# Cross-attention and low-rank FFN on 8 cores: singular values moved from U into V, U's two parts made on GpSimd, new orders

## The chip, the cores and the metric

The kernel runs on the 8 cores of one Trainium2 chip. Each core takes 4 of the 32 sequences and runs the same program on its own data, with no exchange between cores. The metric is the device time in microseconds of the slowest core.

## The reference, cut to what matters

```python
def block(x, ctx):                                   # x, ctx: (32, 64, 512)
    # linear cross-attention, 8 heads of 64, channels = 64, positions n = 512
    q = softmax(heads(Wq @ layernorm(x)), over=d) * 64 ** -0.5
    k = softmax(heads(Wk @ ctx), over=n)
    o = Wo @ ((k @ heads(Wv @ ctx).T).T @ q) + bo
    x = x + o / max(norm(o, over=channels), 1e-12) * g * 8
    # FFN: one 512 x 512 matrix, built from its factors
    W = (U_top * relu(S_top * alpha + beta)) @ Vh_top + (U_tail * S_tail) @ Vh_tail \
        + (U_tail_r * S_tail_r * relu(D)) @ R @ Vh_tail_r
    return x + layernorm(x) @ W.T + bias
```

Written with all 512 ranks, W is U diag(s) V, where the first 64 values of s come out of relu(S_top * alpha + beta), plus a product of rank 4. The kernel takes the mean of V's rows off V, so that the mean in the second layernorm drops out.

## The kernel before

**Tiling.** A core's 4 sequences are 2 pairs; a pair's 2 x 64 channels fill the 128 partitions. Keys go in 16 units of 128 x 512 (`k_...0` to `k_...15`), queries likewise (`q_...0` to `q_...15`). U and V lie in 4 tiles each of 128 ranks x 512.

**Five programs, five orders.** Each engine runs one list of steps: `TENSOR_ORDER`, `SCALAR_ORDER`, `VECTOR_ORDER` and `POOL_ORDER` (lines 58 to 103) are written out, SyncE issues 14 loads at the start and 3 stores at the end. A step `name3` is the call of the function `name` with 3. An engine never goes past a step that waits, so the lists settle what is queued behind what. The engines meet at semaphores alone.

**Keys.** `k_logit` (L416) writes two banks `ps_kl`; VectorE takes the negated maximum (`k_maximum`, L753), ScalarE the exponent (`k_exponent`, L630), TensorE turns it (`k_turn`, L427) and ScalarE copies it out (`k_copy`, L636). `m_product` (L441) multiplies with the context, `g_product` (L452) folds in Wv and Wo, `g_normal` and GpSimd's `g_bias` finish it.

**Queries.** `q_logit` (L469), `q_maximum` (L762), then for the first 4 units `q_shift` on TensorE and for the rest `q_subtract` on VectorE (L768); `q_exponent` on ScalarE, `q_total` (L773) and `q_inverse` (L777) on VectorE, `q_norm` on GpSimd (L352), `q_turn` on TensorE (L489, L493), `q_copy` on ScalarE. `q_norm` v waits for `q_turn` v-2, and `q_subtract` v for `q_norm` v-3, since their buffers are shared.

**W.** The product runs in fp32r with each factor split into a high part (rounded to fp32r) and a low part (what the rounding left). `v_sum` (L677) and `v_centre` (L682) take the mean off V on ScalarE, `v_high` (L686) makes V_hi there, `v_low` (L358) V_lo on GpSimd. `u_high` (L701) scales U by the singular values and rounds it on ScalarE, `u_low` (L817) makes U_lo on VectorE by a multiply and a subtraction. `rank_...` steps make the term of rank 4; `rank_left` is its first product, `rank_split` its copy out of `ps_kl[0]`. `w_product` n is 3 matmuls (L559) of output block n // 4 and rank tile n % 4; the fourth of a block adds the rank-4 term (L562). Block 0 (`w_product0` to `3`) waits tile by tile:

```python
if i == 0:
    pe.wait_ge(v_lo_ok[r], 1)
    pe.wait_ge(u_lo_ok, r + 1)
```

From block 2 on a block waits for `w_low` of two blocks before, as `ps_kl` has two banks. `w_high` and `w_low` split W again.

**Tail.** `o_all` and `o_part` apply G to the turned queries, then `o_copy`, `o_turn`, `o_square`, `ssq_total`, `ssq_clamp`, `norm_pow` (GpSimd, L365), `o_gain`, `residual`, `x1_turn`, `x1_stats`, `x1_high` and `x1_low`. `ffn_all` and `ffn_half` (L567) multiply with W. `y_sum` (L953) adds; each of its three is followed by a store (L332, L335), and the end waits for all three.

The singular values: `singular` 0, 1, 2 (L805, L809, L813) work on one column of `cols_sb` in place.

## Time and profile before

| | us |
|---|---|
| median of 3 runs | 88.29 (88.25 to 90.18) |
| the profiled execution, its own time | 88.03 |
| its span on the slowest core (core 6) | 86.5 |
| spans of the 8 cores | 85.1 to 86.5 |
| granted TensorE clock, mean of each core | 0.997 to 1.000 of 2.4 GHz |
| TensorE / VectorE / ScalarE / GpSimd busy | 76.9 / 68.8 / 56.6 / 35.2 |

The span runs from the first to the last instruction of the core; 1.5 us of the execution lie around it. A matmul's end is modelled, so that a row can run some tenths beyond the start of the next; how long a group of matmuls really took is read from start to start.

### The profile page before, as it was taken

To read this page: it belongs to the slowest core of one execution; us is meant where nothing else is said; L and a number is where in the kernel's file an instruction comes from. 1 tells how busy PE (TensorE), PEld (TensorE's weight loads), DVE (VectorE), ACT (ScalarE), POOL (GpSimd) and SP (SyncE) were. 2 spreads that over 40 slices of the span, in tenths; PEclk is the share of its full clock that TensorE was granted. 3 is DMA by queue.
4 is the path that set the end of the run, shared out by engine and by line. 5 is a ranking of instruction groups with operands and counts; after the bars stand their busy time and mean duration, and the time that the engine had idled before them with its cause. 6 is when DMAs were issued, how large, how long until landed. Compare 5 with 4: busy or idle time off the path is not lost.

```text
span 86.5 us, 2027 instructions; the slowest of 8 cores (85.1 to 86.5 us)
## 1 busy us (share of the span) xinstructions
PE 76.9 (89%) x565; PEld 46.3 (54%) x565; DVE 68.8 (80%) x153; ACT 56.6 (65%) x126; POOL 35.2 (41%) x40
## 2 busy tenths in 40 slices
...
GB/s 7 139 67 234 384 320 311 227 330 326 224 42 0 0 0 0 8 0 0 0 0 0 8 4 4 4 0 0 0 0 0 8 0 0 0 0 0 31 99 124
DMA packets 2531, 6.27 MB, mean 72 GB/s; under 512 B 276, under 2 KB 916, under 8 KB 2264
## 3 DMA queue, kind: packets, MB, share of 16 engines
...
q14 instruction: 6, 0.05, 0.2%
...
## 4 chain that ended last, share of the span: by engine, by line
PE 59%; DVE 12%; issue 9%; DMA 8%; ACT 4%; POOL 2%; SPq 1%; DVEq 1%; ACTq 0%; POOLq 0%
PE ps_kl L559 12%; DMA x_pair<-first 8%; PE ps_q L469 7%; PE ps_mo L499 6%; PE ps_kl L416 6%; PE ps_qt L489 5%; PE ps_kt L427 5%; PE ps_mo L441 4%; DVE U_lo L817 3%; PE ps_q L567 3%; PE ps_kt L493 2%; ACT VO L646 2%; DVE sum_q L773 1%; ACT ek L630 1%; PE ps_qt L499 1%
## 5 line engine op out<-in xcount | busy, mean ns | idle before, releaser
L352 POOL TENSOR_TENSOR qn<-eq,rec_q 128x512 f32<-128x512 f32 x16 | 16.6, 1042 | 23.1 <-DVE rec_q L777 20.7
L630 ACT ACTIVATE ek<-ps_kl,neg_max_k 128x512 f32<-128x512 f32 x16 | 10.9, 689 | 5.6 <-DVE neg_max_k L753 5.6
L753 DVE TENSOR_REDUCE neg_max_k<-ps_kl 128x1 f32<-128x512 f32 x16 | 10.3, 679 | 4.9 <-PE ps_kl L416 4.9
L773 DVE TENSOR_REDUCE sum_q<-eq 128x8 f32<-128x512 f32 x16 | 10.7, 678 | 1.9 <-ACT eq L658 1.6
L636 ACT ACTIVATE ekT<-ps_kt 128x512 f32<-128x512 f32 x16 | 9.6, 602 | 2.0 <-PE ps_kt L427 1.9
L427 PEld LDWEIGHTS ps_kt<-ident,ek 64*128 64x128 f32 x128 | 5.8, 138 | 8.3 <-issue 8.3
L416 PE MATMUL ps_kl<-c_in,wk_sb 64*128 64x512 f32 x32 | 9.5, 668 | 0.8 <-ACT ek L630 0.6
L661 ACT ACTIVATE eq<-eq 128x512 f32<-128x512 f32 x12 | 7.3, 633 | 4.0 <-DVE eq L768 4.0
L469 PE MATMUL ps_q<-wq_sb,x_nrm 64*128 64x512 f32 x32 | 8.8, 624 | 1.1 <-DVE x_nrm L748 0.6
L427 PE MATMUL ps_kt<-ident,ek 64*128 64x64 f32 x128 | 7.2, 230 | 1.5 <-ACT ek L630 0.7
L762 DVE TENSOR_REDUCE neg_max_f<-ps_q 128x8 f32<-128x512 f32 x12 | 7.8, 672 | 0.0
L768 DVE TENSOR_TENSOR eq<-ps_q,neg_max_f 128x512 f32<-128x512 f32 x12 | 7.8, 680 | 0.0
L559 PE MATMUL ps_kl<-U_hi,V_hi 128*128 128x512 f32 x16 | 6.7, 420 | 1.0 <-DVE U_lo L817 1.0
L441 PE MATMUL ps_mo<-ekT,ctxT 128*64 128x512 f32 x32 | 7.5, 601 | 0.0
L358 POOL TENSOR_TENSOR V_lo<-v_sb,V_hi 128x512 fp32r<-128x512 f32 x4 | 5.5, 1392 | 3.4 <-ACT V_hi L686 3.4
L614 PE MATMUL ps_kt<-U_hi 128*128 128x512 f32 x12 | 4.9, 570 | 1.9 <-DVE U_hi L956 1.9
L559 PE MATMUL ps_kl<-U_lo,V_hi 128*128 128x512 f32 x16 | 6.3, 392 | 0.0
L559 PE MATMUL ps_kl<-U_hi,V_lo 128*128 128x512 f32 x16 | 6.2, 390 | 0.0
L670 ACT ACTIVATE qT<-ps_kt 128x512 f32<-128x512 f32 x7 | 4.1, 591 | 2.9 <-PE ps_kt L493 2.9
L489 PEld LDWEIGHTS ps_qt<-ident,qn 128*128 128x128 f32 x36 | 3.8, 140 | 4.2 <-issue 4.0
L489 PE MATMUL ps_qt<-ident,qn 128*128 128x128 f32 x36 | 5.9, 286 | 0.1
L365 POOL TENSOR_TENSOR rnorm<-ssq_c,minus_half 128x2 f32<-128x2 f32 (+2 forms) x4 | 4.3, 1088 | 3.8 <-DVE ssq_c L884 3.8
...
## 6 DMA issues: line engine op xcount, KB each, us to landing
...
u_sb<-u_t SPq DMA_DIRECT2D x1, 1024.0 KB, 16.3
...
c_in<-first SPq DMA_DIRECT2D x1, 256.0 KB, 3.8
x_pair<-first SPq DMA_DIRECT2D x1, 256.0 KB, 6.9
wq_sb<-first SPq DMA_DIRECT2D x1, 256.0 KB, 7.0
```

The costliest lines, as they stand in the source:

```text
L352: pool.tensor_tensor(qn[v % 2][:], eq[v % 3][:], rec_q[:, v, :].unsqueeze(2).to_broadcast([P, HEADS, DH]), ALU.mult).then_inc(q_norm, 1)
L416: last = pe.matmul(ps_kl[b][:], wk_sb[rows_of(b), at], c_in[rows_of(b), p, :], start=True, stop=True)
L427: last = pe.transpose(ps_kt[:, h, j * C:(j + 1) * C], ek[k % 4][r, j * P:(j + 1) * P], ident[r, r])
L441: last = pe.matmul(ps_mo[b * C:(b + 1) * C, :], ctxT[:, 2 * p + b, j, :], ekT[2 * p + b][:, j, :], start=(j == 0), stop=(j == CHUNKS - 1))
L469: last = pe.matmul(ps_q[b][:], x_nrm[rows_of(b), p, at], wq_sb[rows_of(b), :], start=True, stop=True)
L489: last = pe.transpose(ps_qt[:, t * P:(t + 1) * P], qn[v % 2][:, 2 * t:2 * t + 2, :], ident[:])
L559: pe.matmul(ps[:], a[:, r, i * P:(i + 1) * P], b[:, r, :], start=(r == 0 and a is V_hi and b is U_hi), stop=False)
L630: act.activation(ek[k % 4][:], ps_kl[k % 2][:], ACT.Exp, bias=neg_max_k[:, k:k + 1], accum_out=sum_k[:, b // 2, t, b % 2:b % 2 + 1]).then_ ...
L636: act.activation(ekT[b][:, :, t * P:(t + 1) * P].rearrange("p j (h i) -> p j h i", h=2), ps_kt[:, :, 0:BANK // 2].rearrange("p h (j i) -> ...
L753: dve.tensor_reduce(neg_max_k[:, k:k + 1], ps_kl[k % 2][:], AX.X, ALU.max, negate=True).then_inc(k_max, 1)
L762: dve.tensor_reduce(maxima[:], heads(ps_q[v % 2][:]), AX.X, ALU.max, negate=True).then_inc(q_max, 1)
L773: dve.tensor_reduce(sum_q[:, v, :], eq[v % 3][:], AX.X, ALU.add).then_inc(q_sum, 1)
```

## The change

V takes the singular values: `v_centre` now scales each of V's rows by s as it takes the mean off, and `v_sum` scales by -s/512, which stands in a new tile `s_mean`, made by a fourth step `singular3`. U is then split as it lands: `u_high` is a copy into fp32r on GpSimd, `u_low` a subtraction on GpSimd. ScalarE has 4 steps less, VectorE 4 less and one small one more, GpSimd 8 more. The four orders are new throughout; in TensorE's no step is added or taken away.

```diff
+            def u_high(r):
+                pool.wait_ge(u_in, 16)
+                pool.tensor_copy(U_hi[:, r, :], u_sb[:, r, :]).then_inc(u_hi_ok, 1)
+            def u_low(r):
+                pool.wait_ge(u_hi_ok, r + 1)
+                pool.tensor_tensor(U_lo[:, r, :], u_sb[:, r, :], U_hi[:, r, :], ALU.subtract).then_inc(u_lo_ok, 1)
...
             def v_sum(r):
+                if r == 0:
+                    act.wait_ge(s_ok, 4)
                 act.wait_ge(v_in, 16)
-                act.activation(x1b[0][:], v_sb[:, r, :], ACT.Copy, scale=-1.0 / N,
+                act.activation(x1b[0][:], v_sb[:, r, :], ACT.Identity, scale=s_mean[:, r:r + 1],
                                accum_out=v_mean[:, r:r + 1]).then_inc(v_mean_ok, 1)
             def v_centre(r):
-                act.activation(v_sb[:, r, :], v_sb[:, r, :], ACT.Identity, bias=v_mean[:, r:r + 1]).then_inc(v_cen_ok, 1)
+                act.activation(v_sb[:, r, :], v_sb[:, r, :], ACT.Identity, bias=v_mean[:, r:r + 1],
+                               scale=cols_sb[:, COL_S + r:COL_S + r + 1]).then_inc(v_cen_ok, 1)
...
-            def u_high(r):
-                if r == 0:
-                    act.wait_ge(s_ok, 3)
-                    act.wait_ge(u_in, 16)
-                act.activation(U_hi[:, r, :], u_sb[:, r, :], ACT.Identity, scale=cols_sb[:, COL_S + r:COL_S + r + 1]).then_inc(u_hi_ok, 1)
...
+                elif i == 3:
+                    dve.wait_ge(s_ok, 3)
+                    dve.tensor_scalar(s_mean[:], cols_sb[:, COL_S:COL_S + R_TILES], -1.0 / N, None, ALU.mult).then_inc(s_ok, 1)
...
-            def u_low(r):
-                dve.wait_ge(u_hi_ok, r + 1)
-                dve.scalar_tensor_tensor(out=U_lo[:, r, :], in0=u_sb[:, r, :], scalar=cols_sb[:, COL_S + r:COL_S + r + 1],
-                                         in1=U_hi[:, r, :], op0=ALU.mult, op1=ALU.subtract).then_inc(u_lo_ok, 1)
...
 TENSOR_ORDER = ordered("""
-    warm_up0 k_logit0 warm_up1 k_turn0 k_logit1 k_turn1 q_logit0 vo_product0 k_turn2 q_shift0 k_logit2 q_shift1
+    warm_up0 k_logit0 warm_up1 k_turn0 k_logit1 k_turn1 vo_product0 q_logit0 k_turn2 k_logit2 q_shift0 q_shift1
```

VectorE ahead of and in W, before (`U_lo` is `u_low`, `rb_r` is `rank_split`, `eq` is `q_subtract`):

```order
L768 TENSOR_TENSOR eq<-ps_q,neg_max_f 128x512 x2
L773 TENSOR_REDUCE sum_q<-eq 128x8
L817 SCALAR_TENSOR_TENSOR U_lo<-u_sb,cols_sb,U_hi 128x512
L854 SCALAR_TENSOR_TENSOR vr_r<-r_sb,vr_mean,vr_r 4x512
L777 RECIPROCAL rec_q<-sum_q 128x8
L865 TENSOR_TENSOR rb_r<-ps_kl,rb_r 4x512
L762 TENSOR_REDUCE neg_max_f<-ps_q 128x8
L817 SCALAR_TENSOR_TENSOR U_lo<-u_sb,cols_sb,U_hi 128x512 x3
L878 TENSOR_REDUCE ssq<-o_sq 128x8
L773 TENSOR_REDUCE sum_q<-eq 128x8
L884 TENSOR_SCALAR ssq_c<-ssq 128x8
L944 TENSOR_TENSOR W_lo<-ps_kl,W_hi 128x512
```

and in the changed kernel:

```order
L778 TENSOR_REDUCE sum_q<-eq 128x8 x2
L782 RECIPROCAL rec_q<-sum_q 128x8 x2
L857 SCALAR_TENSOR_TENSOR vr_r<-r_sb,vr_mean,vr_r 4x512
L767 TENSOR_REDUCE neg_max_f<-ps_q 128x8 x2
L773 TENSOR_TENSOR eq<-ps_q,neg_max_f 128x512 x2
L865 CAST rb_r<-ps_kl 68x512
L868 TENSOR_TENSOR rb_r<-ps_kl,rb_r 4x512
L767 TENSOR_REDUCE neg_max_f<-ps_q 128x8
L778 TENSOR_REDUCE sum_q<-eq 128x8 x2
L767 TENSOR_REDUCE neg_max_f<-ps_q 128x8
L782 RECIPROCAL rec_q<-sum_q 128x8
L792 TENSOR_TENSOR G_sb<-ps_mo,rec_k 128x512
```

Four instructions of 128 x 512 are gone from the row, the one into `vr_r` stands ahead of the subtractions, and the one into `G_sb` has come up.

GpSimd from the second `rstd` to `rnorm` (`qn` is `q_norm`, `V_lo` is `v_low`), before:

```order
L345 TENSOR_TENSOR rstd<-var,minus_half 128x1
L352 TENSOR_TENSOR qn<-eq,rec_q 128x512 x4
L384 TENSOR_TENSOR G_sb<-G_sb,bo_row 128x512
L352 TENSOR_TENSOR qn<-eq,rec_q 128x512
L358 TENSOR_TENSOR V_lo<-v_sb,V_hi 128x512
L352 TENSOR_TENSOR qn<-eq,rec_q 128x512 x2
L358 TENSOR_TENSOR V_lo<-v_sb,V_hi 128x512
L352 TENSOR_TENSOR qn<-eq,rec_q 128x512
L358 TENSOR_TENSOR V_lo<-v_sb,V_hi 128x512 x2
L365 TENSOR_TENSOR rnorm<-ssq_c,minus_half 128x8
```

and in the changed kernel, from `qn` 7 on (five of the eight new instructions stand ahead of this piece):

```order
L351 TENSOR_TENSOR qn<-eq,rec_q 128x512
L393 TENSOR_TENSOR G_sb<-G_sb,bo_row 128x512
L367 TENSOR_TENSOR U_lo<-u_sb,U_hi 128x512
L351 TENSOR_TENSOR qn<-eq,rec_q 128x512 x2
L367 TENSOR_TENSOR U_lo<-u_sb,U_hi 128x512 x2
L351 TENSOR_TENSOR qn<-eq,rec_q 128x512 x2
L357 TENSOR_TENSOR V_lo<-v_sb,V_hi 128x512 x4
L351 TENSOR_TENSOR qn<-eq,rec_q 128x512
L393 TENSOR_TENSOR G_sb<-G_sb,bo_row 128x512
L351 TENSOR_TENSOR qn<-eq,rec_q 128x512
L374 TENSOR_TENSOR rnorm<-ssq_c,minus_half 128x8
L381 TENSOR_TENSOR x1T<-o_g,xT 128x512
```

Three subtractions for U stand among the `qn`, and the four for V, which were spread among the `qn` before, stand in one piece between `qn` 11 and `qn` 12.

VectorE at the end, before, from the last `residual` steps on (`ek` is `y_sum`):

```order
L904 SCALAR_TENSOR_TENSOR qT<-qT,rnorm,xT 128x64 x4
L953 SCALAR_TENSOR_TENSOR ek<-ps_kl,rstd,x1b 128x512
L913 BN_STATS st<-ps_qt 128x6
L913 BN_STATS st<-ps_kt 128x6
L933 TENSOR_TENSOR x1T_lo<-qT,x1T_hi 128x128 x2
L924 BN_AGGR mv<-st 128x2
L919 TENSOR_TENSOR x1b<-ps_mo,bias_bc 128x256
L928 TENSOR_SCALAR var<-mv 128x1
L919 TENSOR_TENSOR x1b<-ps_qt,bias_bc 128x128
L919 TENSOR_TENSOR x1b<-ps_kt,bias_bc 128x128
L953 SCALAR_TENSOR_TENSOR ek<-ps_q,rstd,x1b 128x256 x2
```

and in the changed kernel, from `var` of the first pair on:

```order
L931 TENSOR_SCALAR var<-mv 128x1
L936 TENSOR_TENSOR x1T_lo<-qT,x1T_hi 128x128
L916 BN_STATS st<-ps_mo 128x6 x2
L916 BN_STATS st<-ps_qt 128x6
L916 BN_STATS st<-ps_kt 128x6
L922 TENSOR_TENSOR x1b<-ps_qt,bias_bc 128x128
L927 BN_AGGR mv<-st 128x2
L936 TENSOR_TENSOR x1T_lo<-qT,x1T_hi 128x128
L931 TENSOR_SCALAR var<-mv 128x1
L956 SCALAR_TENSOR_TENSOR ek<-ps_kl,rstd,x1b 128x512
L922 TENSOR_TENSOR x1b<-ps_kt,bias_bc 128x128
L956 SCALAR_TENSOR_TENSOR ek<-ps_q,rstd,x1b 128x256 x2
```

The first `y_sum` (128 x 512), which came right behind the last `residual`, now has ten small instructions in front of it, and one, into `x1b`, between it and the other two.

## Rows read from the trace of the kernel before

**Rows 1.** Page, busy times; windows view (PE PEld DVE ACT POOL) of 20:56
```profile
PE 76.9 (89%) x565; PEld 46.3 (54%) x565; DVE 68.8 (80%) x153; ACT 56.6 (65%) x126; POOL 35.2 (41%) x40
...
20.00:56.00 36.00, 35.18 (x277) 17.76 (x275) 34.57 (x74) 35.40 (x80) 16.34 (x16) 1.00 0.09 31
```

**Rows 2.** Windows view, same columns, W blocks 0 and 1
```profile
56.06:60.59 4.53, 3.56 (x13) 2.34 (x14) 4.53 (x6) 2.49 (x5) 2.13 (x2) 1.00 0.00 0
...
60.59:63.56 2.97, 2.97 (x15) 2.45 (x14) 2.03 (x8) 0.60 (x1) 2.60 (x2) 1.00 0.00 0
```

**Rows 3.** Timeline of PE (start, us, instruction, idle before), W block 0
```profile
57.19 0.47 PE L559 MATMUL ps_kl<-U_hi,V_hi 128*128 128x512 f32 x1 [0.19 <-DVE U_lo L817]
...
58.89 0.48 PE L559 MATMUL ps_kl<-U_hi,V_hi 128*128 128x512 f32 x1 [0.77 <-DVE U_lo L817]
```

**Rows 4.** Chain that ended last (start, us, what), in W block 0
```profile
56.97 1.79 DVE U_lo L817
```

**Rows 5.** Lines view, GpSimd; tile view of U_lo (ns min/median/max)
```profile
L352 POOL TENSOR_TENSOR qn<-eq,rec_q 128x512 f32<-128x512 f32 x16 | 16.6, 1042 | 23.1 <-DVE rec_q L777 20.7
...
L398 POOL MEMSET VO<- 128x1024 f32 x1 | 1.0, 951 | 0.0
...
L817 DVE SCALAR_TENSOR_TENSOR U_lo<-u_sb,cols_sb,U_hi x4: 739/1149/1774, 52.3 to 58.7; 128x512 fp32r<-128x512 f32 x4
```

**Rows 6.** Timelines of DVE (first two) and POOL (last two)
```profile
46.83 1.15 DVE L837 TENSOR_TENSOR R_r<-r_sb,R_r 4x68 fp32r<-4x68 f32 x1
...
55.48 3.92 DVE L817 SCALAR_TENSOR_TENSOR U_lo<-u_sb,cols_sb,U_hi 128x512 fp32r<-128x512 f32 x3
...
46.62 1.27 POOL L358 TENSOR_TENSOR V_lo<-v_sb,V_hi 128x512 fp32r<-128x512 f32 x1 [3.41 <-ACT V_hi L686]
...
55.22 2.98 POOL L358 TENSOR_TENSOR V_lo<-v_sb,V_hi 128x512 fp32r<-128x512 f32 x2
```

**Rows 7.** Lines view, ScalarE's V steps; timeline of PE, last key turn
```profile
L682 ACT ACTIVATE v_sb<-v_sb,v_mean 128x512 f32<-128x512 f32 x4 | 2.8, 721 | 0.0
...
L686 ACT ACTIVATE V_hi<-v_sb 128x512 fp32r<-128x512 f32 x4 | 2.5, 623 | 0.0
...
47.24 0.46 PE L427 MATMUL ps_kt<-ident,ek 64*128 64x64 f32 x8
```

**Rows 8.** The front: timeline of PE, landing of loads, timeline of DVE
```profile
12.15 1.13 PE L469 MATMUL ps_q<-wq_sb,x_nrm 64*128 64x512 f32 x4 [0.61 <-DVE x_nrm L748]
...
14.11 0.46 PE L427 MATMUL ps_kt<-ident,ek 64*128 64x64 f32 x8
...
vo_sb<-vo_w SPq DMA_DIRECT2D x1, 256.0 KB, 7.2
...
cols_sb<-cols SPq DMA_DIRECT2D x1, 67.0 KB, 7.1
...
10.18 0.18 DVE L740 BATCH_NORM_AGGREGATE mv<-st 128x2 f32<-128x6 f32 x1
...
10.48 0.15 DVE L744 TENSOR_SCALAR var<-mv 128x1 f32<-128x1 f32 x1
```

**Rows 9.** The tail: PE, DVE, SP timelines, landing of stores, windows view
```profile
76.56 0.48 PE L567 MATMUL ps_kl<-W_hi,x1T_hi 128*128 128x512 f32 x1
...
79.92 0.48 DVE L904 SCALAR_TENSOR_TENSOR qT<-qT,rnorm,xT 128x64 f32<-128x64 f32 x2 [0.27 <-POOL rnorm L365]
...
80.32 0.74 DVE L953 SCALAR_TENSOR_TENSOR ek<-ps_kl,rstd,x1b 128x512 f32<-128x512 f32 x1
...
84.01 0.83 SPq L335 DMA_DIRECT2D out<-ek  x2
...
out<-ek SPq DMA_DIRECT2D x1, 256.0 KB, 3.9
...
out<-ek SPq DMA_DIRECT2D x2, 128.0 KB, 1.8
...
82.00:83.00 1.00, 1.00 (x10) 0.97 (x9) 0.95 (x6) 0.00 (x0) 0.34 (x1) 1.00 0.68 256
```

More of the change, by code:

```diff
@@ new lines @@
+    singular2 singular3 q_maximum0 q_maximum1 k_maximum4 k_maximum5 q_total0 q_total1 q_inverse0 q_inverse1
+    q_maximum2 q_maximum3 x_stats1 k_maximum6 q_total2 k_maximum7 x_moments1 q_total3 q_inverse2 x_variance1
+    q_maximum4 q_maximum5 q_subtract4 q_subtract5 rank_scale0 k_maximum8 k_maximum9 q_total4 q_inverse3 q_maximum6
+    q_inverse4 k_inverse0 q_maximum7 q_subtract6 x_normal1 q_subtract7 k_maximum10 k_maximum11 offset0 rank_scale1
+    q_total5 q_total6 q_inverse5 q_inverse6 q_total7 q_maximum8 q_maximum9 k_maximum12 q_inverse7 q_subtract8
```

72 lines of the change are left out of this document (34 added, 38 removed).

## The prediction

> **What bounds the kernel now.** I read four views in this order: the busy times, the windows, TensorE's timeline with the chain that ended last, and the timelines of VectorE and GpSimd. From 20 to 56 us three engines are full at once: TensorE is busy for 35.2 of 36 us, ScalarE for 35.4, VectorE for 34.6, GpSimd for only 16.3 [rows 1]. TensorE's matmuls follow each other without gaps there, so I take TensorE to set the pace, with two others hardly behind it. The one place where it clearly loses time is W's first block: 4.53 us, where the next block, with the same 13 matmuls, takes 2.97 [rows 2]. Both gaps in it were ended by U_lo [rows 3], and the chain of waits runs through VectorE's last U_lo into TensorE [rows 4]. From start to start the block loses 4.53 - 2.97 = 1.56 us; the 0.96 us of idle in rows 3 are less, as modelled ends run over. Behind W, TensorE is busy almost to its end, so what W gains can reach the last product.
>
> **The change, part by part.**
>
> *U_lo leaves VectorE.* Four instructions between 739 and 1774 ns [rows 5], the last three 3.92 us together [rows 6]: 4.7 us. They are what block 0 waits for last. GpSimd's new subtractions should cost what its V_lo costs alone, 1.27 us [rows 6], and the order puts all four ahead of `q_norm10`, some 7 us before W. The wait for U_lo goes: -1.5 us (0.06 is left for the start of a group).
>
> *What is late next: V_lo.* All four V_lo now stand in one piece on GpSimd, and three `v_centre` and three `v_high` in a piece on ScalarE behind the last key copy. I count from the end of the last key turn, 47.24 + 0.4 us [rows 7]; before, W began at 56.06 [rows 2], 8.4 us later, and the steps between are the same but for `q_turn8`, now ahead of that turn, so about 7.8. On ScalarE: key copy 0.5, three centres (0.72 each by the row, 0.62 from start to start as instructions overlap), a query copy 0.5, V_hi 0 another 0.6 [rows 7]: V_hi 0 is there 3.5 us after the turn. V_lo 0 is there at 4.8, V_lo 2 at 7.3 (1.27 each). V_hi 3 waits for the fourth sum, the copy of M behind TensorE's second `m_product`, a query copy and the fourth centre, and comes about 0.5 us before W starts; V_lo 3 then ends 0.8 us after that start. `w_product3` asks for it 9 matmuls later, 9 x 2.97 / 13 = 2.1 us [rows 2]. It fits with 1.3 us to spare: 0.
>
> *U_hi leaves ScalarE.* Four activations of about 0.6 us from start to start. Since I take TensorE to set the pace, I count nothing; they pay for the V steps that come later.
>
> *The copies on GpSimd.* The trace has no such copy on GpSimd. Below, half of the memset of 128 x 1024, 951 / 2 = 0.48 us [rows 5]; above, a subtraction with two full inputs, 1.27 [rows 6]. I take 0.8, nearer to `q_norm`'s 1.04 [rows 5], which reads more. GpSimd then has 4 x 0.8 + 4 x 1.27 = 8.3 us more (7.0 to 10.2 by the ends), in a stretch in which it is idle for 36 - 16.3 = 19.7 [rows 1]. That is hidden as long as each `q_norm` comes before its `q_turn`; the closest I find is `q_norm5`, behind two copies, with about 1 us to spare even at 1.27. TensorE's order makes that room: `q_turn3` now stands behind four `m_product`. Cost 0, at the dear end 0.5.
>
> *VectorE held by GpSimd.* This speaks against the change. The subtraction into R_r, of 4 x 68, takes 1.15 us and ends when GpSimd's V_lo has ended; three U_lo take 3.92 us where one alone takes 0.74, and two V_lo 2.98 instead of 2.54 [rows 5, 6]. So an instruction of VectorE with two inputs in SBUF stands still while GpSimd has one of 128 x 512 under way. The Trainium skill states it as a lock (SBUF — State Buffer, "SBUF: two separate sides"): VectorE and GpSimd share one pair of ports, whoever starts first keeps it for the whole instruction, and the other one is blocked. The trace agrees, with those 1.15 us. In this change the collisions of U_lo with V_lo vanish, but VectorE's ten small steps between 23 and 49 us (rank terms, offset, second x_nrm) meet a GpSimd that is busy for 16.3 + 8.3 = 24.6 of 36 us. At half an instruction, 0.6 us, for some four more of them that is 2.5 us on VectorE. Its results are due 1 to 2.7 us before TensorE uses them, and VectorE's own waits take up a part. Between 0 and 1.5 I take 0.3, nearer to none, as each single hold is shorter than the lead.
>
> *The front.* Before, TensorE idles 0.61 us, starts `q_logit0` at 12.15, then does `vo_product` until 14.11 [rows 8]. Now `vo_product` (0.9 us) comes first, from 11.54 to 12.45; its weights, issued fifth at about 3.4 us, land 7.2 us later, at 10.6 [rows 8]. The next key turn moves from 14.11 to 13.5, -0.6. Against that, four dependent `singular` steps stand ahead of `q_maximum0`, 0.3 us each from start to start as two such steps are [rows 8], 1.0 us or so with 0.4 of it hidden; their constants land at 11.0, in time. Between -0.6 and +0.3 I take -0.3.
>
> *The tail.* No product is added. But the first `y_sum`, done at 81.06 (80.32 + 0.74) before, now stands at VectorE's end. The last `residual` ended 3.8 us after the first FFN product, 80.4 against 76.56 [rows 9]; ten small instructions of 0.2 us or so stand between it and `y_sum` now, so this ends at 3.8 + 2.0 + 0.75, some 6.6 us after that product instead of 4.5. Its store takes 3.9 us to land, the halves 1.8 each [rows 9]. It would land at 10.5; the last landing was at 84.4 + 1.8 = 86.2 before, which is 9.7. That gives back 0.8. As its bytes moved within 82 to 83 us [rows 9], it may land sooner; between 0 and 0.8 I take 0.3.
>
> The sum: -1.5 - 0.3 + 0.3 + 0.3 = -1.2 us. For the profiled execution that is 88.03 - 1.2 = 86.8, with a span of 85.3. That execution lies 0.26 under the median of the runs shown, so I put the time at 86.9.
>
> **Rivals.**
>
> *B, the holds eat the gain.* For it: the rows of the holds, and GpSimd half as busy again. `rank_left` then waits for the rank-4 factor, or `q_logit5` for `q_subtract9`, where I find 1.5 and 1.1 us of room. Against it: VectorE has lost 4.7 us. At 1.2 us more than my 0.3: 88.1.
>
> *C, slower: the stores one after another.* The first store now goes out at most a microsecond ahead of the halves. If they are served in a row, the last lands at 6.6 + 3.9 + 2 x 1.8 = 14.1 instead of 9.7, and 4.4 + 0.3 - 0.3 - 1.5 - 0.3 = +2.6: 90.8. It turns the sign once it delays the last landing by more than 1.5 us. Against it: the halves were issued 0.4 us apart and each landed after 1.8 [rows 9], so they overlapped.
>
> *D, more is gained.* No hold, nothing lost at the stores, all 0.6 at the front: 88.03 - 1.5 - 0.6 = 85.9. For it: ScalarE has less to do in the stretch in which it is full [rows 1].
>
> *E, V_lo takes U_lo's place.* `q_norm11` stands ahead of V_lo; by my count it ends 0.5 us before V_hi 0. Up to 1.8 us late it costs nothing, and each further microsecond costs one. With VectorE 3 us late from holds: +1.2, 88.0.
>
> **How the numbers follow.** My forecast 0.45 (86.1 to 87.6), B 0.2, E 0.12, D 0.15, C 0.05, something else 0.03. The range, 85.7 to 88.9, leaves out C and the ends of B and D. A measurement tells about 2% from no change, here 86.5 and 90.1 us. Below 86.5 lie D, 0.3 of my forecast and a little more: 0.31. Above 90.1 lie C and the far end of B: 0.07. Within: 0.62.
>
> **What would show it.** Right: W's first block takes about 3.0 us, and no U_lo ends an idle time of TensorE; V_lo 3 ends before `w_product3`; GpSimd's subtraction takes 1.27 and its copy 0.5 to 1.3. Wrong: that block over 3.5 us with V_lo as releaser; TensorE idle ahead of `rank_left` or a `q_logit`, released by VectorE; the last landing that of the first store; W starting later than 56 us at all.

## The result, and the profile after

The changed kernel takes 87.34 us, the median of 20 runs; the kernel before, run beside it on the same chips, 88.90. The ratio of the undisturbed runs is 0.9836, with a 95% interval of 0.9811 to 0.9861: faster by 1.6%, some 1.45 us, which is less than 2%. I had said 86.9 in a range of 85.7 to 88.9. The profiled execution took 87.14 us, with a span of 85.6 on its slowest core, number 1; before it was 88.03. That pair differs by 0.9 us only, as x happened to land 0.58 us later on the core that was slowest after. So I compare the two traces by stage, on every core.

| us, on the eight cores | x statistics to W | W to its first rank-4 product | W to first FFN product | first FFN product to last `y_sum` | sum of columns 1, 3, 4 |
|---|---|---|---|---|---|
| before | 46.65 to 46.68 | 4.27 to 4.30 | 20.5 | 7.8 | 74.96 |
| after | 46.38 to 46.42 | 3.17 to 3.22 | 19.3 | 7.72 | 73.44 |

These are differences of starts in the timelines of VectorE and TensorE (the fourth column runs to the end of the last `y_sum`), and the cores agree within 0.1 us or so. The kernel itself is 1.5 us shorter: 0.28 ahead of W, 1.1 in W's first block, 0.1 behind it, 0.07 in the tail.

Busy times from the page, and the windows from 20 to 56 us and of W blocks 0 and 1 (columns PE, PEld, DVE, ACT, POOL), answering [rows 1, 2]:

```profile
PE 76.2 (89%) x565; PEld 45.7 (53%) x565; DVE 64.5 (75%) x150; ACT 55.3 (65%) x122; POOL 42.3 (49%) x48
```

```profile
20.00:56.00 36.00, 35.23 (x273) 17.20 (x270) 33.19 (x69) 34.59 (x77) 23.38 (x24) 1.00 0.08 27
56.34:59.75 3.41, 3.34 (x15) 2.47 (x14) 2.44 (x5) 1.39 (x3) 2.37 (x3) 1.00 0.00 0
59.75:62.72 2.97, 2.97 (x14) 2.25 (x12) 2.65 (x6) 2.61 (x5) 2.97 (x3) 1.00 0.00 0
```

GpSimd is busy for 23.4 of the 36 us instead of 16.3 (I had expected 24.6), VectorE for 1.4 less. Block 0 takes 3.41 us instead of 4.53; block 1 has not changed. TensorE's timeline in block 0, answering [rows 3]:

```profile
58.06 0.39 PE L568 MATMUL ps_kl<-U_hi,V_lo 128*128 128x512 f32 x1
58.29 0.39 PE L568 MATMUL ps_kl<-U_lo,V_hi 128*128 128x512 f32 x1
58.75 0.47 PE L568 MATMUL ps_kl<-U_hi,V_hi 128*128 128x512 f32 x1
```

Matmuls start every 0.23 us; here one is 0.46 behind its predecessor. That is `w_product3`, the last group of the block. No U_lo is named any more. GpSimd's timeline (its `u_high0`, `u_low0`, `q_norm9`, `u_low2` and `3`, `q_norm10` and `11`, all `v_low`) and the tile views of U_hi and U_lo, answering [rows 5, 6]:

```profile
25.82 0.61 POOL L362 CAST U_hi<-u_sb 128x512 fp32r<-128x512 f32 x1
26.58 1.28 POOL L367 TENSOR_TENSOR U_lo<-u_sb,U_hi 128x512 fp32r<-128x512 f32 x1
...
47.43 1.15 POOL L351 TENSOR_TENSOR qn<-eq,rec_q 128x512 f32<-128x512 f32 x1 [2.42 <-PE ps_qt L498]
48.54 2.96 POOL L367 TENSOR_TENSOR U_lo<-u_sb,U_hi 128x512 fp32r<-128x512 f32 x2
51.46 2.04 POOL L351 TENSOR_TENSOR qn<-eq,rec_q 128x512 f32<-128x512 f32 x2
53.46 5.00 POOL L357 TENSOR_TENSOR V_lo<-v_sb,V_hi 128x512 fp32r<-128x512 f32 x4
```

```profile
L362 POOL CAST U_hi<-u_sb x4: 607/610/806, 25.8 to 36.9; 128x512 fp32r<-128x512 f32 x4
L367 POOL TENSOR_TENSOR U_lo<-u_sb,U_hi x4: 1270/1275/1723, 26.6 to 49.8; 128x512 fp32r<-128x512 f32 x4
```

V_lo begins at 53.46, as soon as `q_norm11` ends, and its last step ends at 58.46. W started at 56.34; I had V_lo 3 ready 0.8 us after that, it is 2.1. `w_product3` asks for it just then. The subtraction takes what I said, the copy 0.61 instead of 0.8.

The row of `q_norm9`, at 47.43, names a query turn as the end of its wait. By the code `q_norm9` needs `q_turn7`, which began at 40.91, and `q_inverse9`, which is the first of these two rows of VectorE's timeline. So it was `q_inverse9` that came last. The second row is `rank_basis1`, with two inputs in SBUF, which was under way when `q_norm9` could start:

```profile
46.70 0.19 DVE L782 RECIPROCAL rec_q<-sum_q 128x8 f32<-128x8 f32 x1
46.93 0.74 DVE L850 SCALAR_TENSOR_TENSOR Bm_r<-r_sb,r_tmp,Bm_r 4x512 fp32r<-4x512 f32 x1
```

ScalarE's centring and summing, by the lines view, answering [rows 7]:

```profile
L693 ACT ACTIVATE v_sb<-v_sb,v_mean,cols_sb 128x512 f32<-128x512 f32 x4 | 3.0, 807 | 0.0
L688 ACT ACTIVATE x1b<-v_sb,s_mean 128x512 f32<-128x512 f32 x4 | 2.9, 724 | 0.0
```

The centre was 721 ns there, the sum 641. Both have a per-partition scale now.

The front, answering [rows 8] (TensorE's `q_logit0` and the next key turn; VectorE's first and last singular step and `q_maximum0`, `1`):

```profile
12.70 1.13 PE L478 MATMUL ps_q<-wq_sb,x_nrm 64*128 64x512 f32 x4 [0.35 <-DVE x_nrm L753]
14.28 0.47 PE L436 MATMUL ps_kt<-ident,ek 64*128 64x64 f32 x8 [0.45 <-ACT ek L639]
```

```profile
13.67 0.14 DVE L810 TENSOR_TENSOR s_tmp<-cols_sb 64x1 f32<-64x1 f32 x1
...
14.43 0.17 DVE L818 TENSOR_SCALAR s_mean<-cols_sb 128x4 f32<-128x4 f32 x1
14.53 1.29 DVE L767 TENSOR_REDUCE neg_max_q<-ps_q 128x8 fp32r<-128x512 f32 x2
```

From the x statistics (9.96 here, 9.38 before) the key turn stands at 4.32 instead of 4.73 us: 0.4 sooner, and not 0.6, since it now waits for its exponent.

The tail, answering [rows 9]: the first FFN product, the first `y_sum` and the two halves, the issues of the stores, their landing:

```profile
75.68 0.48 PE L576 MATMUL ps_kl<-W_hi,x1T_hi 128*128 128x512 f32 x1
```

```profile
81.33 0.75 DVE L956 SCALAR_TENSOR_TENSOR ek<-ps_kl,rstd,x1b 128x512 f32<-128x512 f32 x1
...
82.52 0.88 DVE L956 SCALAR_TENSOR_TENSOR ek<-ps_q,rstd,x1b 128x256 f32<-128x256 f32 x2 [0.24 <-DVE x1b L922]
```

```profile
82.17 0.34 SPq L331 DMA_DIRECT2D out<-ek  x1
83.08 0.82 SPq L334 DMA_DIRECT2D out<-ek  x2
```

```profile
out<-ek SPq DMA_DIRECT2D x1, 256.0 KB, 2.0
out<-ek SPq DMA_DIRECT2D x2, 128.0 KB, 1.8
```

The first `y_sum` ends 6.4 us behind the first FFN product (I had 6.6), and its 256 KB land in 2.0 us, where they took 3.9. So the halves still land last.

### The profile page after: what moved, and what is told of

Same layout as the page of the kernel before. It is cut to its first block, busy times and chain, and to the rows that moved or that the text cites. A ratio compares the mean times of both kernels' runs of the same rounds, so it can differ in the third digit from the quotient of the medians.

```text
span 85.6 us, 2032 instructions; the slowest of 8 cores (83.8 to 85.6 us)
## 1 busy us (share of the span) xinstructions
PE 76.2 (89%) x565; PEld 45.7 (53%) x565; DVE 64.5 (75%) x150; ACT 55.3 (65%) x122; POOL 42.3 (49%) x48
## 3 DMA queue, kind: packets, MB, share of 16 engines
q1 hardware_dynamic: 2520, 6.13, 24.6%
## 4 chain that ended last, share of the span: by engine, by line
PE 69%; DMA 9%; issue 6%; ACT 5%; DVE 4%; SPq 1%; DVEq 1%; POOL 1%; ACTq 0%; POOLq 0%
PE ps_kl L568 14%; DMA x_pair<-first 9%; PE ps_mo L450 9%; PE ps_q L478 7%; PE ps_mo L508 6%; PE ps_qt L498 6%; PE ps_kl L425 6%; PE ps_kt L436 5%; PE ps_kt L502 3%; PE ps_kl L576 3%; ACT ek L639 3%; PE ps_mo L461 2%; DVE neg_max_k L758 2%; ACT VO L655 1%; PE ps_qt L508 1%
## 5 line engine op out<-in xcount | busy, mean ns | idle before, releaser
L676 ACT ACTIVATE qT<-ps_qt 128x512 f32<-128x512 f32 x9 | 5.5, 606 | 0.5 <-PE ps_qt L498 0.3
L508 PE MATMUL ps_mo<-qT,G_sb 128*64 128x512 f32 (+1 forms) x32 | 5.6, 492 | 0.0
```

The lines of the kernel that those rows point to most:

```text
L508: last = pe.matmul(bank_at[b * C:(b + 1) * C, :], G_sb[:, p, t, b, :], qT[2 * p + b][:, t, q_at], start=(t == 0), stop=(t == TILES - 1))
```

## The experiments

In the tables below the columns are those of the table above. Each figure is what most cores show; a core that stands apart is told. All were timed in five rounds against the kernel before, on the same chip. The kernel before's medians beside them lie between 88.66 and 89.33 us, so I compare ratios and stages, not medians.

### The new code in the old orders, and the new front alone

`e1_old_orders` keeps the changed code and takes back all four orders; U's steps had to be put somewhere on GpSimd:

```diff
against the kernel before, in the orders:
+ GpSimd: x_rstd1 [u_high0 u_low0] q_norm4 [u_high1 u_high2] q_norm5 q_norm6 [u_high3] q_norm7 g_bias0 [u_low1]
+   ... q_norm9 [u_low2] q_norm10 v_low1 [u_low3] q_norm11
+ VectorE: k_maximum3 [singular0 singular1 singular2 singular3] q_maximum0
```

> The changed arithmetic (singular values in V, U's two parts on GpSimd) in the orders of the kernel before: only U's steps are put among GpSimd's, and the four singular steps stand early on VectorE. My theory (the gain is the wait for U_lo that is gone, and the new orders only make room for it): W's first block falls from 4.28 to about 3.0 to 3.2 us from its start to its last matmul, and the time is 1.0 to 1.3 us under the kernel before, ratio 0.986 to 0.989; the 0.3 us of the front are missing. Rival (the orders are what gives the time; in the old ones GpSimd's eight instructions delay the query units): TensorE waits for a normalised query unit, and the ratio is 0.995 or more.

| | to W | block 0 | W to FFN | to `y_sum` | ratio |
|---|---|---|---|---|---|
| `e1_old_orders` | 47.43 (two cores 47.8, 48.0) | 2.83 | 19.03 | 7.78 | 0.988 (0.982 to 0.994) |

The ratio is the theory's. Block 0 without any wait is 2.83 us: the whole stall was 4.28 - 2.83 = 1.45 us. But W starts 0.75 us later. VectorE was held here (this step on the four rank rows took 0.74 us on core 0 of the kernel before), and a query turn waited for GpSimd. The timelines of VectorE and TensorE on core 1:

```profile
52.89 1.60 DVE L856 SCALAR_TENSOR_TENSOR vr_r<-r_sb,vr_mean,vr_r 4x512 fp32r<-4x512 f32 x1
54.52 0.20 DVE L781 RECIPROCAL rec_q<-sum_q 128x8 f32<-128x8 f32 x1
```

```profile
56.22 0.47 PE L501 MATMUL ps_kt<-ident,qn 64*128 64x64 f32 x8 [0.23 <-POOL qn L350]
```

0.3 of the 0.75 us stand from `q_logit1` on, as in `e10_scale_only` below. The other 0.45 lie behind `q_logit7`: from there to W it takes 3.30 us on every core, in the kernel before 2.85. The second row above is `q_inverse11`, right behind the held step; `q_norm11` follows on GpSimd from 54.92 to 55.96, and `q_turn11` waits for it, so that it starts 1.32 us behind `g_product1` instead of 1.03. This hold reaches TensorE, with 0.3 us.

`e2_front_only` is the kernel before with TensorE's new front:

```diff
- k_turn1 q_logit0 vo_product0 k_turn2 q_shift0 k_logit2 q_shift1 k_turn3
+ k_turn1 vo_product0 q_logit0 k_turn2 k_logit2 q_shift0 q_shift1 k_turn3
```

> The kernel before with only the front of TensorE's order changed: the product of Wv and Wo ahead of the first query product, and the shift behind the third key product. Theory: from the first statistics of x to the start of W it is 0.3 to 0.6 us shorter than 46.7 us, since the four singular steps that cost VectorE 1 us in the changed kernel are not there; ratio 0.993 to 0.997. Rival (the front is hidden by ScalarE's chain between 16 and 21 us): W starts at the same distance, ratio 0.999 to 1.001.

| | to W | block 0 | W to FFN | to `y_sum` | ratio |
|---|---|---|---|---|---|
| `e2_front_only` | 47.25 (two cores 48.4, 48.6) | 4.28 | 20.5 | 7.8 | 1.011 (1.005 to 1.017) |

It loses 0.6 us; neither view had that. Core 1's timelines of VectorE and TensorE:

```profile
17.44 0.69 DVE L773 TENSOR_REDUCE sum_q<-eq 128x8 f32<-128x512 f32 x1 [1.96 <-ACT eq L658]
18.04 1.28 DVE L753 TENSOR_REDUCE neg_max_k<-ps_kl 128x1 f32<-128x512 f32 x2
```

```profile
19.90 0.46 PE L427 MATMUL ps_kt<-ident,ek 64*128 64x64 f32 x8 [0.81 <-ACT ek L630]
```

`q_total0` stands ahead of `k_maximum4` on VectorE. Its exponent now comes later, so VectorE idles 1.96 us, and a maximum for which all is there waits behind it; the key exponent and the key turn follow.

### U_lo back on VectorE, and the first y_sum early

`e3_ulo_vector` is the changed kernel with the four subtractions on VectorE; `e4_early_sum` the changed kernel with `y_sum0` right behind `residual3`, as before:

```diff
e3 - POOL: u_low0 ... u_low1 ... u_low2 u_low3
   + VectorE: u_low0 rank_rest0 ... rank_split1 u_low1 u_low2 u_low3
e4 - VectorE: ... residual3 x1_variance0 ... x1_variance1 y_sum0 x1_bias3 y_sum1 y_sum2
   + VectorE: ... w_low3 x1_variance0 ... residual3 y_sum0 ... x1_variance1 x1_bias3 y_sum1 y_sum2
   + GpSimd: norm_pow1 x1_rstd0 norm_pow2 norm_pow3 x1_rstd1
```

> The changed kernel with U's low part back on VectorE, as a plain subtraction, the first ahead of the small vr_r step and three behind the rank term's split, while U's high part stays on GpSimd. Theory: the three collide with V's low parts on GpSimd, take 1.0 to 1.8 us each again, and W's first block waits for them: block 0 is 3.8 to 4.5 us, and the time is 0.6 to 1.3 us over the changed kernel, ratio to the kernel before 0.990 to 0.999. Rival (any place is good enough, since VectorE idles 1.6 us at the start of W): block 0 stays at 3.2, ratio 0.984.

> The changed kernel with the first y_sum back behind the last residual, its variance behind the last low part of W and its power ahead of the second norm_pow. Theory (nothing was given back at the stores, as all three landed 1.8 to 2.0 us after their issue): no gain at the last landing; the sum of 0.66 us delays the low part that the last products wait for, so the time is 0 to 0.5 us longer, ratio 0.984 to 0.990. Rival (the late store costs): the time is 0.3 to 0.8 us shorter than the changed kernel, ratio 0.975 to 0.981.

| | to W | block 0 | W to FFN | to `y_sum` | ratio |
|---|---|---|---|---|---|
| `e3_ulo_vector` | 46.7 (one core 48.1) | 3.65 | 21.0 | 7.37 | 1.006 (1.002 to 1.010) |
| `e4_early_sum` | 46.4 (one core 46.8) | 3.19 | 19.3 | 8.02 | 0.990 (0.986 to 0.994) |

With U_lo on VectorE all of the gain is gone: 1.6 us by the stages, more than the 0.6 to 1.3 that I expected. Its steps are held by GpSimd's V_lo again (tile view: 675 ns at best, 1779 at worst), and block 0 waits for them:

```profile
57.31 0.47 PE L567 MATMUL ps_kl<-U_hi,V_hi 128*128 128x512 f32 x1 [0.52 <-DVE U_lo L824]
```

```profile
L824 DVE TENSOR_TENSOR U_lo<-u_sb,U_hi x4: 675/1105/1779, 47.7 to 57.1; 128x512 fp32r<-128x512 f32 x4
```

Block 0 explains 0.46 us, the stretch ahead of W 0.3. The largest part, 21.0 - 3.65 against 19.3 - 3.19, 1.2 us, lies behind block 0, where TensorE waits for G, a query and x1, which GpSimd gets late from VectorE; 0.35 comes back in the tail. The new orders are made for a VectorE without this work.

The early `y_sum` costs 0.3 us: VectorE idles 0.36 us for its product and adds for 0.66, the last products wait 0.24 us for the low part of x1 behind it, and the halves are issued later. The late store, which I had charged with 0.3 us, is the cheaper way. The issues and landings of e4:

```profile
80.54 0.34 SPq L330 DMA_DIRECT2D out<-ek  x1
83.50 0.82 SPq L333 DMA_DIRECT2D out<-ek  x2
```

```profile
out<-ek SPq DMA_DIRECT2D x1, 256.0 KB, 2.7
out<-ek SPq DMA_DIRECT2D x2, 128.0 KB, 1.8
```

### The old front in the changed kernel, and the key order that e2 lacked

`e5_old_front` undoes e2's edit in the changed kernel. `e8_front_and_keys` adds to e2 one move on VectorE:

```diff
- q_maximum0 q_maximum1 q_total0 k_maximum4 k_maximum5 q_total1
+ q_maximum0 q_maximum1 k_maximum4 k_maximum5 q_total0 q_total1
```

> The changed kernel with TensorE's steps up to k_turn2 and the shifts in their old order (q_logit0 ahead of vo_product0, k_logit2 between the two shifts), all other orders the new ones. Theory: in the changed kernel the new front is worth little, because key turns wait for the exponents anyway (k_turn2 waited 0.45 us for one) and q_logit0 waits for the load of vo on several cores; what e2 lost (0.6 us and more) was lost where VectorE's old order kept k_maximum4 and 5 behind q_total0, and that does not arise here. So from the x statistics to the W loop 46.2 to 46.7 us (46.4 in the changed kernel), the rest as there, and the time within 0.3 us of the changed kernel, 0.983 to 0.988 of the kernel before. Rival: the front is harmful in itself (e2 was 0.6 us and more slower with it alone), then undoing it gains 0.5 us or more: the stretch is 45.9 or less and the ratio 0.979 or below. Second rival: the front is what gained the 0.28 us ahead of the W loop; then undoing it gives 46.7 and 0.987.

> The kernel before with TensorE's new front, as in e2, and one more step moved: on VectorE k_maximum4 and k_maximum5 stand ahead of q_total0, as in the changed kernel. Theory: e2 lost 0.6 us because q_total0 (which waits for q_exponent0, now later) stood ahead of these two on VectorE and held the keys of the next chunk; with them ahead the loss is gone: from the x statistics to the W loop 46.4 to 46.8 us where the vo load is early (46.65 before, 47.2 in e2), and the time 0.996 to 1.004 of the kernel before. Rival: the loss sits in TensorE's order itself (k_logit2 ahead of q_shift0 makes the queries late, or q_logit0 behind the vo load), then the stretch stays at 47.1 or more and the ratio at 1.006 or more.

| | to W | block 0 | W to FFN | to `y_sum` | ratio |
|---|---|---|---|---|---|
| `e5_old_front` | 46.85 (one core 47.8) | 3.15 | 19.25 | 7.72 | 0.989 (0.983 to 0.995) |
| `e8_front_and_keys` | 46.56 (one core 47.0) | 4.28 | 20.5 | 7.8 | 1.002 (0.999 to 1.006) |

e8 confirms the reading of e2: with the maxima ahead, 0.7 of its loss is gone and the front is 0.1 us better than the old one. e5 goes against my theory and for its second rival: in the changed kernel the new front is worth 0.45 us. One core of e5 is a microsecond later still. On it the four singular steps, ahead of `q_maximum0`, waited for the load of their constants:

```profile
12.94 0.15 DVE L810 TENSOR_TENSOR s_tmp<-cols_sb 64x1 f32<-64x1 f32 x1 [0.83 <-DMA cols_sb<-cols]
```

### The next wait in block 0, and the copies on ScalarE

`e6_u_low_sooner` and `e7_copies_on_scalar` are the changed kernel with

```diff
e6 - POOL: q_norm8 q_norm9 u_low2 u_low3 q_norm10
   + POOL: q_norm8 u_low2 q_norm9 u_low3 q_norm10
e7 - POOL: u_high0 u_low0 ... u_high1 u_high2 ... u_high3 q_norm7 g_bias0 u_low1
   + POOL: q_norm7 u_low0 u_low1 g_bias0
   + ScalarE: q_copy3 u_high0 ... q_copy4 u_high1 ... q_copy6 u_high2 ... q_copy7 u_high3
```

> The changed kernel with u_low2 one q_norm earlier and u_low3 one q_norm earlier on GpSimd (after q_norm8 and q_norm9 instead of both after q_norm9), so that one subtraction falls into the idle stretch ahead of q_norm9 (GpSimd idle from about 45.3 to 47.4 us in the changed kernel). Theory: V_lo took U_lo's place in W block 0 for about 0.25 to 0.45 us, because the V_lo steps begin when q_norm11 ends and the two u_low steps in a row had pushed that; with one of them 1.3 us sooner V_lo 3 is ready some 1 us sooner, w_product3 waits for nothing, and W's start to the first rank-4 product is 2.8 to 2.95 us instead of 3.19 (2.83 where all waits are gone, in e1). The time is 0.2 to 0.4 us below the changed kernel. Rival: the gap is TensorE's own or the V_hi side's; then block 0 stays at 3.15 to 3.25 and the time is the same. Second rival: the freed place makes q_norm9 or another step of GpSimd late (queued behind a subtraction held with VectorE), and the stretch before W grows by what the block gains.

> The changed kernel with U_hi made as plain copies on ScalarE (one each after q_copy3, 4, 6 and 7) instead of on GpSimd; the subtractions stay on GpSimd, u_low0 and 1 after q_norm7. Nothing else is moved. My prediction put the leaving of ScalarE at 0 us. Theory now: ScalarE is the engine that the keys and queries turn through in this stretch, so four copies of 0.6 to 0.8 us there (0.73 us per 512 elements in the kernel before) are partly on the path: the stretch from the x statistics to the W loop grows by 0.3 to 1.5 us over the changed kernel's 46.4, and block 0 changes by less than 0.3 us. Rival (the prediction's term): ScalarE's idle time takes them, the stretch stays at 46.3 to 46.6 and the time within 0.2 us of the changed kernel.

| | to W | block 0 | W to FFN | to `y_sum` | ratio |
|---|---|---|---|---|---|
| `e6_u_low_sooner` | 46.42 (one core 47.85) | 2.87 | 18.97 | 7.72 | 0.982 (0.976 to 0.988) |
| `e7_copies_on_scalar` | 48.0 | 2.87 | 18.96 | 7.74 | 1.001 (0.997 to 1.004) |

e6 shows that the gap in block 0 was V_lo's. V_lo now starts 0.7 us sooner, counted from the x statistics, and waits for ScalarE's V_hi instead of being late itself; the group that was 0.46 us behind its predecessor follows after 0.22 (GpSimd's timeline, then TensorE's):

```profile
52.47 3.74 POOL L358 TENSOR_TENSOR V_lo<-v_sb,V_hi 128x512 fp32r<-128x512 f32 x3 [0.43 <-ACT V_hi L699]
56.61 1.30 POOL L358 TENSOR_TENSOR V_lo<-v_sb,V_hi 128x512 fp32r<-128x512 f32 x1 [0.39 <-ACT V_hi L699]
```

```profile
58.06 0.39 PE L569 MATMUL ps_kl<-U_lo,V_hi 128*128 128x512 f32 x1
58.28 0.40 PE L569 MATMUL ps_kl<-U_hi,V_hi 128*128 128x512 f32 x1
```

e7 was the surprise: four plain copies on ScalarE cost 1.6 us ahead of W. Block 0 gives 0.3 back, and by the ratio nothing of the gain is left. Up to 30 us the starts are those of the changed kernel. Then, from the first copy at 33.4 us to the last at 42.5, everything slides; four copies at 0.52 us from start to start are 2.1 us. So ScalarE had room for about 0.5 us more in this stretch. ScalarE's timeline, and TensorE's:

```profile
33.41 0.62 ACT L710 ACTIVATE U_hi<-u_sb 128x512 fp32r<-128x512 f32 x1
33.94 0.68 ACT L639 ACTIVATE ek<-ps_kl,neg_max_k 128x512 f32<-128x512 f32 x1
```

```profile
41.86 1.13 PE L425 MATMUL ps_kl<-c_in,wk_sb 64*128 64x512 f32 x4 [0.56 <-ACT ek L639]
```

### vo_product in its old place

`e9_vo_behind` is e6 with one move back on TensorE:

```diff
- k_turn1 vo_product0 q_logit0 k_turn2 k_logit2
+ k_turn1 q_logit0 vo_product0 k_turn2 k_logit2
```

> The version of e6 (u_low2 and u_low3 one q_norm sooner) with vo_product0 behind q_logit0 again, as in the kernel before; k_logit2 stays ahead of both shifts. It splits the front in two. Theory: what the front gives in the changed kernel (0.43 us by e5) comes from k_logit2 ahead of both shifts, and q_logit0 behind vo_product0 only adds the risk of a late vo load (e6's core 0 had q_logit0 5.2 us behind the x statistics and came to W 1.4 us late). So from the x statistics to the W loop 46.3 to 46.5 us on every core, q_logit0 at 2.7 to 2.8 behind the statistics on every core, and the time 0 to 0.3 us below e6. Rival: the gain came from vo_product0 filling TensorE's gap ahead of q_logit0; then the stretch is 46.7 to 46.85, as in e5, and the time 0.3 us above e6.

| | to W | block 0 | W to FFN | to `y_sum` | ratio |
|---|---|---|---|---|---|
| `e9_vo_behind` | 46.43 (46.7 and 49.3 on two cores) | 2.87 | 18.96 | 7.72 | 0.976 (0.972 to 0.980) |

The theory holds: of the two moves in the front, `k_logit2` ahead of both shifts is the one that counts. But the expectation names a wrong cause for e6's late core. The timeline of that core shows no wait for a load. Its key product of four matmuls took 2.08 us instead of 1.13, the pace of the warm-up matmuls there, until about 14 us, though the granted clock of that stretch reads 1.00. The late core of e9 has a mean granted clock of 0.956 in this execution: its `q_logit0` takes 2.08 us too, after 1.92 us of idle, and there the granted clock from 12 to 18 us reads 0.50 of 2.4 GHz. The medians of e6 and e9, 86.94 and 86.88, do not tell the two apart, and their ratios differ mostly by the runs of before beside them. Both are ahead of the changed kernel by the stages, by 0.33 us of the 73.44.

### One part alone, and no work on U at all

`e10_scale_only` is the kernel before in its old orders, U's parts on their old engines, and only the singular values moved; `e11_no_u_work` the changed kernel with U's work taken away, so that its result leaves out the product of U and V:

```diff
e10 + v_sum: scale=s_mean[:, r:r + 1]; v_centre: scale=cols_sb[:, COL_S + r:COL_S + r + 1]
    + ScalarE u_high: activation(U_hi, u_sb, Copy); VectorE u_low: tensor_tensor(U_lo, u_sb, U_hi, subtract)
    + VectorE: ... k_maximum3 singular0 singular1 singular2 singular3 q_maximum0
e11 + POOL, at the start: memset of U_hi[:, 1:, :] and U_lo to 0
    - tensor_copy(U_hi[:, r, :], ...); tensor_tensor(U_lo[:, r, :], ...)
    + tensor_copy(U_hi[:, r, 0:1], ...); tensor_tensor(U_lo[:, r, 0:1], ...)
```

> One part of the change alone: in the kernel before, in its old orders, the singular values go into V (one per-partition scale in v_centre and v_sum, the fourth singular step, all four ahead of q_maximum0), U_hi is a plain copy still on ScalarE and U_lo a plain subtraction still on VectorE, each where it stood. My prediction put this part at -0.3 to +0.3 us. Theory: instruction lengths stay (0.72 to 0.81 us for v_centre, 1.15 us for U_lo), so block 0 stays at 4.2 to 4.35 us to its first rank-4 product, the stretch from the x statistics to the W loop at 46.6 to 47.1 and the time within 0.4 us of the kernel before, ratio 0.997 to 1.004. Rival: the four singular steps ahead of q_maximum0 (1.0 us on VectorE) are on the path of the front: the stretch is 47.3 or more and the ratio 1.007 or more. That would mean that the change carries a cost of its own which its new orders hide.

> The changed kernel without U's work: U_hi and U_lo are filled with zeros at the program's start, and each u_high and u_low step on GpSimd works on one column instead of 512, so that the product of U and V is left out of the result, while TensorE does the same matmuls. It removes 2.4 us of copies and 5.3 us of subtractions from GpSimd and with them their hold on VectorE. Theory: of the changed kernel's cost for this work only the residue in block 0 is on the path, and holds on VectorE cost little (my term was +0.3, 0 to 1.5): block 0 goes from 3.19 to 2.85, the stretch from the x statistics to the W loop from 46.4 to 46.1 to 46.4, the whole 0.3 to 0.6 us below the changed kernel, about that of e6 (0.982) or 0.3 us below. Rival: the holds and late q_norms cost more than I took, 0.8 us or more; then the stretch is 45.6 or less and the ratio 0.973 or below.

| | to W | block 0 | W to FFN | to `y_sum` | ratio |
|---|---|---|---|---|---|
| `e10_scale_only` | 47.4 | 4.01 | 20.2 | 7.68 | 1.008 (1.003 to 1.012) |
| `e11_no_u_work` | 46.4 | 2.87 | 18.98 | 7.74 | 0.981 (0.975 to 0.987) |

e10's rival holds: in the old orders moving the singular values costs 0.73 us ahead of W. 0.3 of it stands from `q_logit1` on (8.2 us behind the x statistics instead of 7.9). The other 0.43 lie behind `q_logit7`, from which it takes 3.27 us to W instead of 2.85. Block 0 is 0.28 us shorter, but its first rank-4 product still comes 0.45 us later than in the kernel before (51.4 against 50.95 us behind the x statistics): the later start of W has hidden a part of the wait for U_lo.

The stretch between the two tells what TensorE waits for. From `q_logit1` to `q_logit7` it takes 35.92 us in the kernel before, e8, e10 and e1, on all of their cores within 0.03 us. e1 has two of the four copies into U_hi, some 1.0 us, less on ScalarE there, and nothing moves. Behind `q_logit7` e10 and e1 lose the same 0.4 us by different waits: in e10 `q_turn10` starts 1.24 us behind `q_logit7` and not 0.96, in e1 it is `q_turn11` that is 0.3 us late, behind the hold. That both come to W at about 47.4 is a coincidence.

e11 takes 6.5 us of busy work from GpSimd, and W starts at the same time. Block 0 gains 0.32 us, as in e6. So 0.32 us is all that U's work costs in the changed kernel, and e6's one move recovers it. Holds are not absent in e11: the `vr_r` step takes 1.56 us there, held by the `q_norm` steps, and 0.97 in the changed kernel. Here they reach nothing that TensorE waits for.

`e12_scale_later` is e10 with the singular steps spread:

```diff
- VectorE: k_maximum3 singular0 singular1 singular2 singular3 q_maximum0
+ VectorE: q_maximum3 singular0 ... x_moments1 singular1 ... x_variance1 singular2 ... q_inverse3 singular3
```

> e10 (the singular values in V, all old orders, U's parts on ScalarE and VectorE) with the four singular steps no longer in a row ahead of q_maximum0 but one by one behind q_maximum3, x_moments1, x_variance1 and q_inverse3. e10 came to the W loop 0.73 us later than the kernel before: 0.3 us of it stood from q_logit1 on (8.2 us behind the x statistics instead of 7.9), 0.4 us came between q_logit7 and W. Theory: the first 0.3 us is the four steps ahead of q_maximum0 (they started it 0.7 us later), the other 0.4 us is ScalarE's scaled steps, which take 0.1 us more each (v_centre 0.75 instead of 0.66 us, v_sum likewise). So q_logit1 is back at 7.9 to 7.95, k_logit4 at 15.4 to 15.5 (15.74 in e10), and the stretch at 46.95 to 47.15, ratio 1.003 to 1.006. Rival: VectorE has no room at the later places either, so k_logit4 stays at 15.7 or more and the stretch at 47.3 or more. Second rival: the 0.4 us are caused by the first 0.3; then the stretch goes back to 46.6 to 46.75.

| | to W | block 0 | W to FFN | to `y_sum` | ratio |
|---|---|---|---|---|---|
| `e12_scale_later` | 47.1 | 4.0 | 20.2 | 7.67 | 1.000 (0.996 to 1.004) |

The stretch is what the theory said, 47.1, and `q_logit1` is back at 7.89. The ratio is below the 1.003 that I expected, as block 0 and what follows give back the rest. The 0.4 us that stay are on ScalarE. Its timeline, two sums and two centres in a row:

```profile
49.89 0.71 ACT L687 ACTIVATE x1b<-v_sb,s_mean 128x512 f32<-128x512 f32 x1
...
51.08 0.72 ACT L687 ACTIVATE x1b<-v_sb,s_mean 128x512 f32<-128x512 f32 x1 [0.38 <-ACT x1b L687]
...
51.80 1.50 ACT L692 ACTIVATE v_sb<-v_sb,v_mean,cols_sb 128x512 f32<-128x512 f32 x2
53.21 0.57 ACT L678 ACTIVATE qT<-ps_kt 128x512 f32<-128x512 f32 x1
```

From the first sum to the query copy it takes 3.32 us. In the kernel before, on the same core, this was 2.66 (50.12 to 52.78). The copy is the one that `q_turn10` needs; TensorE's timeline has `q_logit7` and this turn 1.25 us apart, the kernel before 0.96 (52.91 to 53.87):

```profile
52.68 1.13 PE L477 MATMUL ps_q<-wq_sb,x_nrm 64*128 64x512 f32 x4
53.93 0.46 PE L501 MATMUL ps_kt<-ident,qn 64*128 64x64 f32 x8
```

In e1, where U_hi is no longer on ScalarE, they are 0.96 apart again. So the copies that leave ScalarE do pay for the longer V steps.

## Why the prediction came out as it did

The time, 86.9, was within 0.5 us, and the ratio that it implies (86.8 / 88.03 = 0.986) lies at the edge of the interval. (The last step had a slip: 86.8 and the 0.26 us between the execution and the median make 87.1, not 86.9.) The sum was -1.2, the stages say -1.5. Block 0 gave 1.1 us where I had 1.5. Ahead of W there are 0.28 us, where my terms cancelled (front -0.3, holds +0.3). Behind block 0 there is 0.06, and the tail gave 0.07, where I had it lose 0.3. That misses of 0.3 to 0.4 us with different signs left the sum so near is luck.

The stages of the experiments make a path from one kernel to the other (columns 1, 3 and 4 added, in us): before 74.96, e10 75.29, e1 74.24, e5 73.82, after 73.44, e6 73.11. Hence:

- **Singular values into V: +0.33 in the old orders** (+0.73 ahead of W, -0.3 in block 0, -0.1 in the tail). I had priced only the four small steps on VectorE, +0.3 at worst, and they measured 0.3 (e12). The other 0.43 ahead of W I left out. `v_centre` gets a second per-partition operand and `v_sum` its first. I worked with the 0.72 us of [rows 7] for the centre; it became 0.81, and the sum went from 0.64 to 0.72. The Trainium skill has this price (ScalarE: Activation LUTs, "What ACT_TABLE_LOAD costs"): each 128 x 1 pointer operand of an ACTIVATE adds about 93 ns. The runs agree, with 83 to 86 ns for each. That these steps make `q_turn10` late is read from the timelines; no run took them alone away.
- **U's parts onto GpSimd, in the old orders: -1.05.** I had -1.5 for the wait. It was 1.45 by e1's 2.83, and of this e10 already took 0.28 and e1 1.18. The step on block 0 was right in mechanism and size.
- **New orders but the front: -0.42.** -0.58 ahead of W, which I had at 0, and nearly all of it in the last steps ahead of W: e1 took 3.30 us from `q_logit7` on, 0.45 more than the kernel before, and the new orders are without that loss. Against the kernel before they gain 0.15 us (38.62 us from `q_logit1` to W on all cores, before 38.77). "Since I take TensorE to set the pace, I count nothing" held as far as it went: taking two copies off ScalarE moved nothing in the 35.92 us, and it paid for the V steps behind them. e7 shows how near ScalarE is behind: for copies at those places it has room for 0.5 us, and what goes beyond comes through. The rest is +0.32 in block 0, which is the next point, and -0.16 behind it.
- **V_lo takes U_lo's place: +0.32 in block 0**, my rival E, of which the forecast had 0. This is the step that failed. I had V_lo ready 1.3 us early, and it came just as `w_product3` asked for it, since `q_norm11` ended 4.8 us behind the last key turn, where I had counted 3.0. (Rival E had up to 1.8 us of this for nothing, which is near what was measured.) `q_norm9` had to wait for `q_inverse9`, and GpSimd itself was held by VectorE, which I had not counted: `q_norm9` ended 1.69 us behind `q_inverse9` (0.2 and 1.04 would be usual), and the two `u_low` behind it took 2.96 us, 0.4 more than alone, with `vr_r` beside them. By these rows the holds are an estimated 0.8 us of the 1.8. e6 undid the wait by moving `u_low2`; no run took the holds away. The mechanism was named, its size missed.
- **The front on TensorE: -0.38** (-0.45 ahead of W), where I had -0.6 for it and -0.3 with the singular steps. The size was near, but it is `k_logit2` ahead of the shifts that pays (e9), not `vo_product0` ahead of `q_logit0`, on which my -0.6 rested. And it pays only with the keys' maxima ahead of the query's sum on VectorE (e2, e8), a dependence that I had not seen.
- **VectorE held by GpSimd: 0 in the changed kernel**, where I had +0.3 (0 to 1.5). The holds are real: `vr_r` took 0.97 us there, 1.56 in e11, which starts W at the same time, and 1.60 in e1. In e1 one does reach TensorE, with 0.3 us, since `q_inverse11` stands right behind it. Rival B is refuted for this kernel.
- **The tail: -0.07**, where I had +0.3. The late store landed in 2.0 us, not in 3.9. I had named this as possible and taken a middle value. Rival C is refuted: the stores overlap.

In short: the large term was right, V_lo took 0.3 of it back, and the holds and the tail (+0.6) did not come. Rival D, "more is gained", asked for nothing lost to V_lo.

Of what I said would show it wrong, two did not come: block 0 stayed under 3.5 us, at 3.41, and the last landing was that of the halves. The third did: W started at 56.34, later than 56. Counted from its x statistics it was 0.28 us sooner, so the sign was badly chosen.

What stays open: why a scaled sum begins 1.19 us after the sum ahead of it (49.89 to 51.08), where an unscaled one began after 0.80 (50.12 to 50.92), and why the cores of one execution get x up to 2.8 us apart. No experiment went after either.
